# Attention layer with a quantised linear: the values' group, the projection turns and the shift split change places

**Profiler page.** How to read it: one execution, slowest core, us unless ns; L and a number is a source line. 1 busy time by engine, 2 the same in 40 slices (tenths; PEclk the granted TensorE clock), 3 DMA queues, 4 the chain that set the end, 5 groups by cost and what they waited for, 6 DMA issues and landing times.

```text
span 780.1 us, 12240 instructions
## 1 busy us (share of the span) xinstructions
PE 684.9 (88%) x4431; PEld 192.1 (25%) x4431; DVE 673.4 (86%) x806; ACT 581.9 (75%) x1112; POOL 194.8 (25%) x341
## 2 busy tenths in 40 slices
PE   5489999999999989989899989899899899899751
PEld 3012222322222222223222222223222122222120
DVE  4898898899999888898999888898999789997177
ACT  3017888888888878788888878788788678888820
POOL 2400301101012415251311425251320113231413
PEclk9557999999999999999999999999999999999985
DMA  3760002323041103342051103341051100000300
GB/s 93 199 133 1 15 16 96 96 67 83 17 109 49 29 15 96 96 95 56 15 137 50 41 3 96 96 96 55 16 129 29 29 15 15 15 15 16 113 24 27
DMA packets 40348, 46.64 MB, mean 60 GB/s; under 512 B 8032, under 2 KB 22496, under 8 KB 40288
## 3 DMA queue, kind: packets, MB, share of 16 engines
q1 hardware_dynamic: 40288, 45.86, 21.9%
HBM read 22.32 MB, written 23.53 MB: 59 GB/s over the span
## 4 chain that ended last, share of the span: by engine, by line
PE 46%; DVE 33%; issue 8%; ACT 7%; DMA 4%; POOL 1%; SPq 0%; ACTq 0%; POOLq 0%; DVEq 0%
DVE neg_max L875 27%; PE psum L577 20%; PE psum L561 11%; PE psum L523 10%; ACT probs L827 3%; ACT heads_sb L795 2%; PE psum L594 2%; DVE stats L921 1%; PE psum L613 1%; DVE denom L894 1%; DMA denom<-head_outputs 1%; DVE shift_turned L883 1%; PE psum L602 1%; PE psum L631 1%; DMA denom<-inverse_sums 1%
## 5 line engine op out<-in xcount | busy, mean ns | idle before, releaser
L875 DVE TENSOR_REDUCE neg_max<-psum 128x1 f32<-128x1024 f32 x512 | 604.4, 1216 | 62.2 <-PE psum L523 57.0
L827 ACT ACTIVATE probs<-psum 128x512 f32<-128x512 f32 x1024 | 537.3, 604 | 151.2 <-PE psum L561 147.7
L523 PE MATMUL psum<-k_stack,q_stack 51*128 51x512 bf16 x1024 | 319.7, 395 | 38.9 <-DVE neg_max L875 23.6
L561 PE MATMUL psum<-q_stack,k_stack 53*128 53x512 bf16 x1024 | 274.0, 388 | 12.6 <-ACT probs L827 8.6
L577 PE MATMUL psum<-probs,v_stage 128*32 128x512 f32 x2048 | 274.7, 608 | 5.4 <-ACT heads_sb L795 5.0
L561 PEld LDWEIGHTS psum<-q_stack,k_stack 53*128 53x128 bf16 x1024 | 69.7, 93 | 278.8 <-ACT probs L827 246.9
L523 PEld LDWEIGHTS psum<-k_stack,q_stack 51*128 51x128 bf16 x1024 | 90.6, 95 | 177.2 <-DVE neg_max L875 148.0
L1194 POOL TENSOR_TENSOR shift_parts<-neg_max,zeros 128x16 bf16<-128x16 f32 x32 | 7.0, 220 | 280.1 <-DVE neg_max L875 280.1
L577 PEld LDWEIGHTS psum<-probs,v_stage 128*32 128x32 f32 x2048 | 41.4, 108 | 77.7 <-issue 58.0
L1221 POOL TENSOR_TENSOR v_stage<-v_full,bias_all 128x32 f32<-128x32 f32 x128 | 29.4, 268 | 0.1
L1229 POOL TENSOR_TENSOR x_res<-x_res,bias_all 128x1024 f32<-128x1024 f32 x4 | 9.4, 2362 | 58.2 <-DMA x_res<-in_x 58.2
(11 more groups left out here) (102 smaller groups left out, 280.9 us busy)
## 6 DMA issues: line engine op xcount, KB each, us to landing
head_outputs<-heads_sb SPq DMA_DIRECT2D x32, 256.0 KB, 2.0
q_stack<-query_rows SPq DMA_DIRECT2D x32, 192.0 KB, 4.1
k_stack<-key_rows_scratch SPq DMA_DIRECT2D x32, 192.0 KB, 5.2
query_rows<-q_parts SPq DMA_DIRECT2D x18, 256.0 KB
key_rows_scratch<-k_parts SPq DMA_DIRECT2D x18, 256.0 KB
x_in<-in_x SPq DMA_DIRECT2D x4, 512.0 KB, 4.4
x_res<-in_x SPq DMA_DIRECT2D x4, 512.0 KB, 6.6
numer<-head_outputs SPq DMA_DIRECT2D x3, 512.0 KB, 4.9
```

The costliest lines, as they stand in the source:

```text
L523: mm = nc.tensor.matmul(max_slot(k)[:, kh, :], q_stack[rows, slot, head // 2, q0:q0 + 128], k_stack[rows, slot, head // 2, kh * 512:(kh + ...
L561: nc.tensor.matmul(ring(exp_turn(h, 2 * k + n)), k_stack[rows, slot, head // 2, kt * 128:(kt + 1) * 128], q_stack[rows, slot, head // 2, q ...
L827: nc.scalar.activation(probs[:, k, n, :], ring(exp_turn(h, 2 * k + n)), ACT.Exp)\
L875: nc.vector.tensor_reduce(neg_max[:, h % 2, column:column + 1], max_slot(k), op=ALU.max, axis=AX.XY, negate=True).then_inc(max_taken, 1)
```

**Old kernel.**

| | before |
|---|---|
| time, median of 3 runs (lowest to highest) | 781.39 us (780.31 to 782.21) |
| profiled execution: its time, its span | 782.04 us, 780.1 us |
| TensorE matmul busy | 684.9 us, 88% of the span |
| VectorE busy | 673.4 us, 86% |
| ScalarE busy | 581.9 us, 75% |
| GpSimd busy | 194.8 us, 25% |
| chain that ended last, by engine | PE 46%, DVE 33%, issue 8%, ACT 7%, DMA 4% |

**Task.**

```python
x = L0_attn_x                                     # (4, 1024, 128), float32
x = _layernorm(x + _L0_attn_ref(x, Wq, bq, Wk, bk, Wv, bv, Wo, bo))
x = _layernorm(x + _L0_ffn_ref(x, weight, bias, delta_w, delta_act))

# attention: 16 heads of 8
q, k, v = proj(Wq, bq), proj(Wk, bk), proj(Wv, bv)
scores = einsum('bqhd,bkhd->bhqk', q, k) / sqrt(8) + alibi_bias
out = einsum('bhqk,bkhd->bqhd', softmax(scores), v)
return einsum('bld,ed->ble', out, Wo) + bo

# ffn: both operands rounded to FP4 in blocks of 32, with a power-of-two scale
x_q = mxfp4_pseudo_quant(x, delta_act)
w_q = mxfp4_pseudo_quant(weight, delta_w)
return einsum('bsd,od->bso', x_q, w_q) + bias
```

**Modification.** The values' group moves from between the second score matmul and the second exponent matmul of an odd unit to behind that exponent matmul. The two projection turns of a half stand after units 6 and 12, one each. VectorE's statistics of a residual move from units 11 to 14 of halves 2 and 6 to units 0 to 3 of halves 3 and 7, the moments to units 4 and 5. On GpSimd the shift split stands ahead of the biased residual, the attended product, the root and normalisation of each norm, and the biased norm; the roots move to halves 3 and 7.

```diff
-OWN_TURNS = 2
+OWN_AT = (6, 12)
+OWN_TURNS = len(OWN_AT)
...
-    return h * (EXPS + OWN_TURNS) + e + (OWN_TURNS if e >= EXPS // 2 and h < HALVES - 1 else 0)
+    passed = sum(e >= 2 * (k + 1) for k in OWN_AT) if h < HALVES - 1 else 0
+    return h * (EXPS + OWN_TURNS) + e + passed
...
-    return h * (EXPS + OWN_TURNS) + EXPS // 2 + n
+    return h * (EXPS + OWN_TURNS) + 2 * (OWN_AT[n] + 1) + n
...
 # TensorE
                             if more:
                                 max_half(mb, mh, mk, n)
-                            if n == 1 and (k == 1 or k == 3):
-                                if h > 0:
-                                    weigh_values(b, h - 1, KT - 2 + k // 2)
-                                elif not first:
-                                    weigh_values(tb, HALVES - 1, KT - 2 + k // 2)
-                            if n == 1 and k >= 5 and k % 2 == 1:
-                                weigh_values(b, h, (k - 5) // 2)
                             wait_bank(b, exp_turn(h, 2 * k + n), first, last)
                             exp_half(h, k, n)
+                        if k == 1 or k == 3:
+                            if h > 0:
+                                weigh_values(b, h - 1, KT - 2 + k // 2)
+                            elif not first:
+                                weigh_values(tb, HALVES - 1, KT - 2 + k // 2)
+                        if k >= 5 and k % 2 == 1:
+                            weigh_values(b, h, (k - 5) // 2)
...
 # TensorE and ScalarE
-                        if k == 7:
-                            for n in range(2):
-                                if not own_work(h, n, first, last):
-                                    continue
+                        if k in OWN_AT:
+                            n = OWN_AT.index(k)
+                            if own_work(h, n, first, last):
...
 # VectorE
-                        if (h, k) in ((2, 15), (6, 15)) and not first:
-                            dve.wait_ge(tail_v, v_tail(tb, "stats1" if h == 2 else "stats2"))
+                        if (h, k) in ((3, 4), (7, 4)) and not first:
+                            dve.wait_ge(tail_v, v_tail(tb, "stats1" if h == 3 else "stats2"))
...
-                            part = (2 * (k - 11), 2 * (k - 11) + 2)
-                            if h in (2, 6) and 11 <= k <= 14:
-                                row_stats(tb, "residual1" if h == 2 else "residual2", all_tiles, part)
-                            if h in (2, 6) and k == 15:
+                            if h in (3, 7) and k < 4:
+                                row_stats(tb, "residual1" if h == 3 else "residual2", all_tiles, (2 * k, 2 * k + 2))
+                            if h in (3, 7) and k == 4:
                                 row_moments(all_tiles, (0, KT // 2))
-                            if h in (3, 7) and k == 0:
+                            if h in (3, 7) and k == 5:
                                 row_moments(all_tiles, (KT // 2, KT))
...
 # GpSimd
-                    if h == 0 and not first:
-                        x_biased(tb)
                     if h == 1 and not first:
                         stage_values(b, SLOTS - 1)
-                        attended(tb)
-                    if h == 3 and not first:
-                        normalise(tb, 1, normed)
-                    if h == 7 and not first:
-                        normalise(tb, 2, res)
                     if h == 4 and not first:
                         make_z(tb)
                         clip(tb)
-                        normed1_biased(tb, (0, KT))
                     if h < HALVES - 1:
                         split_shift(b, h + 1)
                     elif not last:
                         split_shift(nb, 0)
+                    if h == 0 and not first:
+                        x_biased(tb)
+                    if h == 1 and not first:
+                        attended(tb)
                     if h == 2 and not first:
                         residual1(tb)
+                    if h == 3 and not first:
                         root(tb, 1, (0, KT))
+                        normalise(tb, 1, normed)
+                    if h == 4 and not first:
+                        normed1_biased(tb, (0, KT))
...
                     if h == 6 and not first:
                         residual2(tb)
+                    if h == 7 and not first:
                         root(tb, 2, (0, KT))
+                        normalise(tb, 2, res)
```

More of the change, by code:

```diff
@@ L106 @@
 EXPS = 2 * PAIRS
-OWN_TURNS = 2
+OWN_AT = (6, 12)
+OWN_TURNS = len(OWN_AT)
 def exp_turn(h, e):
-    return h * (EXPS + OWN_TURNS) + e + (OWN_TURNS if e >= EXPS // 2 and h < HALVES - 1 else 0)
+    passed = sum(e >= 2 * (k + 1) for k in OWN_AT) if h < HALVES - 1 else 0
+    return h * (EXPS + OWN_TURNS) + e + passed
 def own_turn(h, n):
-    return h * (EXPS + OWN_TURNS) + EXPS // 2 + n
+    return h * (EXPS + OWN_TURNS) + 2 * (OWN_AT[n] + 1) + n
 EXP_TURNS = {exp_turn(h, e): (h, e) for h in range(HALVES) for e in range(EXPS)}
+OWN_TURN_AT = {own_turn(h, n): (h, n) for h in range(HALVES - 1) for n in range(OWN_TURNS)}
 ROW_TURNS = HALVES * EXPS + (HALVES - 1) * OWN_TURNS
-assert ROW_TURNS % 3 == 0
+assert ROW_TURNS % 3 == 0 and len(EXP_TURNS) + len(OWN_TURN_AT) == ROW_TURNS
 def own_work(h, n, first, last):
@@ L132, in occupant @@
     while p >= 0 and p not in EXP_TURNS:
-        h, n = divmod(p, EXPS + OWN_TURNS)
-        if own_work(h, n - EXPS // 2, first, last):
+        h, n = OWN_TURN_AT[p]
+        if own_work(h, n, first, last):
             return p
@@ L539, in wait_bank @@
                 else:
-                    h, n = divmod(p, EXPS + OWN_TURNS)
-                    n -= EXPS // 2
+                    h, n = OWN_TURN_AT[p]
                     if h == 0:
```

**After the run.** Faster: a run takes 3.0% less time than it did.

The changed kernel takes 756.73 us (756.31 to 756.89, 4 runs) against 780.85 us before: 0.9696 of it, 95% interval 0.9666 to 0.9725. The profiled span falls from 780.1 to 754.8 us, by 25.3.

The account below looks back on a forecast made before the run. TensorE and VectorE, busy 88% and 86%, were taken to bound the kernel's middle together. A gain of 0.8 to 1 us in each of 28 halves, 22 to 28 us in all, led to 758 us, range 741 to 775.

Parts of the forecast that it names:

- Splitting the two projection turns of a half: Middle halves: halving the 4.1 us stretch without new scores for VectorE gains 0.8 to 1 us in each of 28 halves.
- a deficit of about 0.8 us per cluster, most of it covered by the reduction in hand: Units 5 to 7 and 11 to 13: TensorE needs some 1.45 us each, VectorE 1.18; its current reduction hides most.
- The exponent matmul's place beside a score matmul: Odd units: no longer alone behind the values, it saves about 0.2 us each, mostly where TensorE isn't awaited.
- The earlier shift split: GpSimd's shift split, placed earlier, may return the 2 or 3 us that two late shifts cost.
- The way to the other side: 256 odd units: exponent matmul before the values waits 0.2 us for ScalarE; half on the path gives about 784 us; slower 0.10.
- 20.3 us of VectorE's work and 1 us of gaps per half: Middle halves: what stays after the change, about 20.3 us of VectorE's own work plus 1 us of small gaps.
- a lump: After unit 7's second score matmul: 4.1 us of other TensorE work, starving VectorE about 1.7 us once in a half.

**Why the total came out right and its parts did not.**

The forecast was 758 us and the measured time 756.73, but the gain came from elsewhere than the forecast said. That the total fits is luck: one term was put far too high and another far too low, by about as much.

- *Splitting the two projection turns of a half was to bring nearly everything, 22 to 28 us.* This step failed. With the values' group left in its old place, splitting the turns (beside the same later statistics and earlier shift split) made the kernel slower, 781.20 us against 777.08. Behind the values' move it brought 9.2 us (765.94 to 756.73), or 7 us when each is set against the kernel before of its own measurement. The failed part is "a deficit of about 0.8 us per cluster, most of it covered by the reduction in hand". Split, the turns returned some 0.3 us in each of the 28 halves, not 0.8 to 1. These are the times from the start of one values' group to the start of the next, two units later, without a turn and with the projection of the values in between, in four kernels that differ in these two things alone:

| us | no turn (shortest) | both turns | one turn |
|---|---|---|---|
| group ahead of exponent matmul 2 | 2.39 | 4.38 | 3.69 |
| group behind it | 2.40 | 4.54 | 3.16 |

In the old order two single turns lengthen a half by 2.6 us (twice 3.69 less 2.39), the two together by 2.0; with the group moved it is 1.5 against 2.1. One reason stands in the trace. In the old order the exponent matmul whose bank the single turn takes stood behind the group, so its exponential is late, and the turn waits for it:

```profile
322.63 1.16 PE L605 MATMUL psum<-wT,xT 128*128 128x128 f32 x8 [0.25 <-ACT probs L829]
```

Such waits of the turns sum to 9.9 us there; the profile of the changed kernel lists none. VectorE felt the split turns too: a half of the first batch row still had gaps of 0.69 and 0.52 us around one (0.37 and 0.31 us in the changed kernel), and halves without any turn grew, one from 20.17 to 20.41 us. How much of the loss is this wait and how much the later scores of the third point, no run separates.

- *The exponent matmul's place beside a score matmul was to save about 0.2 us per odd unit, "mostly where TensorE isn't awaited".* The size per unit was about right, its weight was not. The values' move alone took the kernel from 782.68 to 769.24 us, and it is what lets the split pay: without it the whole change is worth nothing (781.20 us, ratio 0.9984). **This is the main cause of the measured outcome.**
- Why it weighs so much: the chain that ended last runs from the values' group over an exponent matmul to the scores that VectorE reduces next. In the old order the odd unit's second exponent matmul comes first behind the values' group. It uses the same half of the array's rows as the next unit's score matmuls, and the first of these starts only after it, 1.22 us after the start of the group. In the new order that exponent matmul runs ahead of the group, and the score matmul starts 1.00 us after the group's start. These are the medians of the middle of the span (115 to 620 us, no turn in between), 1.22 us in each of the four kernels with the old order and 1.00 us in each of the four with the new. VectorE so gets these scores 0.22 us sooner, and the share of the exponent matmuls in the chain fell from 11% to 5%.

The kernel before shows it on TensorE (scores L523, exponents L561, values L577). The odd unit's second score matmul (335.57) has no exponent matmul beside it. Behind the group two exponent matmuls start together, the odd unit's second and the next unit's first (x2 at 336.87), and the score matmul follows at 337.10, 1.22 us after the group's start:

```profile
335.34 0.39 PE L523 MATMUL psum<-k_stack,q_stack 51*128 51x512 bf16 x1 [0.58 <-DVE neg_max L875]
335.35 0.39 PE L561 MATMUL psum<-q_stack,k_stack 53*128 53x512 bf16 x1
335.57 0.38 PE L523 MATMUL psum<-k_stack,q_stack 51*128 51x512 bf16 x1
335.88 1.06 PE L577 MATMUL psum<-probs,v_stage 128*32 128x512 f32 x8
336.87 0.39 PE L561 MATMUL psum<-q_stack,k_stack 53*128 53x512 bf16 x2
337.10 0.38 PE L523 MATMUL psum<-k_stack,q_stack 51*128 51x512 bf16 x1
```

In this stretch of the changed kernel, right behind a turn, each score matmul (L527) starts within 0.01 us of an exponent matmul (L564), in the odd unit ahead of the group too, and the next scores start 1.00 us after the group:

```profile
301.09 0.39 PE L527 MATMUL psum<-k_stack,q_stack 51*128 51x512 bf16 x1
301.10 0.39 PE L564 MATMUL psum<-q_stack,k_stack 53*128 53x512 bf16 x1
301.32 0.38 PE L527 MATMUL psum<-k_stack,q_stack 51*128 51x512 bf16 x1
301.32 0.38 PE L564 MATMUL psum<-q_stack,k_stack 53*128 53x512 bf16 x1
301.63 1.07 PE L580 MATMUL psum<-probs,v_stage 128*32 128x512 f32 x8
302.63 0.39 PE L527 MATMUL psum<-k_stack,q_stack 51*128 51x512 bf16 x1
```

The two kinds of matmul of one unit lie in different halves of the array's rows, since they take heads of opposite parity; the odd unit's exponent matmuls and the next unit's score matmuls share a half. The Trainium skill, "TensorEngine Tiling (Array Packing)", section Key Properties, says that different tiles can execute weight loads and matmuls in parallel; the equal starts above agree. That this place of the exponent matmul is the cause rests on these rows and on the exclusion of the waits for ScalarE: with the exponentials cut to half their columns and both turns together the values' move still brings 22.3 us (773.45 to 751.12); no run undid the pairing alone. TensorE's pace as such does not explain it: in the old order with the short exponentials two units took as little as 2.18 us (group at 342.11 to group at 344.30), less than the 2.3 us that VectorE takes for two when it runs without a gap (16 in 18.44 us).

- *The earlier shift split was to return 2 or 3 us.* With the later statistics it brought 5.6 us alone (777.08 against 782.68), about twice as much. The late shift in the last batch row cost VectorE 3.21 us of waiting, the half after it another 1.3 us.
- *The way to the other side was that the exponent matmul ahead of the values waits for ScalarE, 0.2 us in each odd unit, and delays the next scores.* The wait came, at about this size, but it only gave back what the move saves behind the group. In most odd units of the changed kernel the exponent matmul starts some 0.2 us or more after the score matmul, released by ScalarE (its weight load is PEld):

```profile
119.97 0.38 PE L527 MATMUL psum<-k_stack,q_stack 51*128 51x512 bf16 x1
120.17 0.09 PEld L564 LDWEIGHTS psum<-q_stack,k_stack 53*128 53x128 bf16 x1 [0.32 <-ACT probs L829]
...
120.50 1.07 PE L580 MATMUL psum<-probs,v_stage 128*32 128x512 f32 x8
```

The group then starts a median 0.52 us after the odd unit's second score matmul, where it was 0.31 us in the old order. With the short exponentials it is 0.31 us in both orders, and the move brings 22.3 us instead of 13.4. Time in which TensorE stood idle for an exponential ahead of an exponent matmul fell from 8.6 to 6.0 us in the changed kernel, and rose, to 22.6 us, where the turns were split and the values left in their old place.
- *20.3 us of VectorE's work and 1 us of gaps per half* was near: two middle halves take 20.87 and 21.60 us, with 19.08 and 20.77 us of VectorE's work.

Over batch rows (from one shift's transpose to the one eight halves later in the trace), the split of the turns after the values' move takes 172.62 us to 167.52 in each of the two middle rows, but 165.88 to 166.20 in the first and 140.05 to 141.94 in what the trace has of the last. There about half of the turns are empty: a half of the first row without any turn took 19.52 us with both slots after unit 7 and 20.35 with the slots apart, with two gaps of 0.53 us. By the code, an exponent matmul behind an empty slot finds the bank of the exponential two back instead of three; that this is the reason was not tested.

**What to carry to other kernels.**

Where two engines share the limit, look at what stands first in the queue behind a long group: here a matmul that VectorE doesn't wait for held up, by 0.22 us in every odd unit, one that it does wait for. Smoothing a lump is not a gain in itself: splitting the same two turns cost 4.1 us in one order of the queue and brought 7 to 9 us in the other, so it has to be tried in the order in which it is to stand. Matmuls that use different halves of the array's rows should stand next to each other in the queue; in this kernel a group that uses all rows belongs outside such a pair, not in it. A right total does not bear out the sum behind it: take the parts out one at a time.

**What the runs showed of the hardware.**

Two score matmuls and two exponent matmuls of 51 and 53 rows and 512 columns took TensorE 0.53 to 0.54 us in pairs (301.09 to 301.63 in the timeline, at a granted clock of 1.00). Of two in the same half of the rows the second started 0.23 us after the first (336.87 to 337.10), while a matmul of the other half, which the program issues behind both, started together with the first. And with exponentials of half the columns (389 ns on average instead of 603), VectorE ran 16 reductions without a gap in 18.44 us, 1.15 us each, though the profile gives one 1.22 us: each starts some 0.07 us before the one ahead of it has ended.
